# The order of all steps on five engines, with other PSUM banks and dummy transposes, in a fused transformer block

**Profiler page.** The page is one execution under the profiler, slowest core; times in us unless marked ns, Lnnn a source line. Parts: engine busy times, 40 slices in busy tenths (PEclk is TensorE's granted clock), DMA queues, the critical chain, the costliest instruction groups (busy, mean ns, idle before and its releaser), DMA issues.

```text
span 247.1 us, 5980 instructions; the slowest of 8 cores (242.6 to 247.1 us)
## 1 busy us (share of the span) xinstructions
PE 225.7 (91%) x2077; PEld 189.5 (77%) x2077; DVE 206.4 (84%) x389; ACT 154.0 (62%) x311; POOL 166.6 (67%) x222
## 2 busy tenths in 40 slices
...
PEclk9999999869999999999995999999889998899999
...
## 3 DMA queue, kind: packets, MB, share of 16 engines
...
## 4 chain that ended last, share of the span: by engine, by line
PE 32%; DVE 26%; POOL 16%; issue 10%; DMA 9%; ACT 5%; SPq 1%; POOLq 0%; DVEq 0%; ACTq 0%
DVE maxima L1007 7%; PE psum L96 4%; POOL h L651 4%; PE psum L1431 4%; PE psum L98 4%; PE psum L97 4%; PE psum L1514 3%; DVE rounded L87 3%; PE psum L1336 3%; DMA region<-in_xT 3%; DMA probs<-in_w_tok 3%; PE psum L1447 3%; PE psum L1350 2%; PE psum L1308 2%; POOL region L646 2%
## 5 line engine op out<-in xcount | busy, mean ns | idle before, releaser
L1007 DVE TENSOR_REDUCE maxima<-psum 128x2 f32<-128x648 f32 (+2 forms) x56 | 44.8, 842 | 2.7 <-PE psum L1336 1.4
L1233 ACT ACTIVATE probs<-psum 128x648 f32<-128x648 f32 (+2 forms) x64 | 39.1, 656 | 8.1 <-PE psum L1350 5.2
L96 PE MATMUL psum<-gate_up,rounded 128*128 128x512 f32 (+3 forms) x90 | 34.5, 383 | 1.6 <-DVE rounded L91 1.2
L882 POOL TENSOR_SCALAR_AFFINE_SELECT probs<-probs 128x256 f32<-128x256 f32 (+2 forms) x64 | 33.6, 552 | 1.2 <-ACT probs L1233 1.1
L98 PE MATMUL psum<-gate_up,rounded 128*128 128x512 f32 (+3 forms) x90 | 32.2, 358 | 0.0
L97 PE MATMUL psum<-gate_up,rounded 128*128 128x512 f32 (+3 forms) x90 | 32.1, 357 | 0.0
L1156 ACT ACTIVATE rounded<-psum 128x384 fp32r<-128x384 f32 (+2 forms) x49 | 20.3, 449 | 17.0 <-PE psum L1308 16.9
L96 PE MATMUL psum<-rounded 128*128 128x256 f32 (+2 forms) x82 | 26.3, 321 | 0.0
L1514 PE MATMUL psum<-rounded 128*128 128x256 f32 x187 | 25.2, 290 | 0.0
L97 PE MATMUL psum<-rounded 128*128 128x256 f32 (+2 forms) x82 | 24.6, 300 | 0.0
L98 PE MATMUL psum<-rounded 128*128 128x256 f32 (+2 forms) x82 | 24.6, 300 | 0.0
...
## 6 DMA issues: line engine op xcount, KB each, us to landing
...
```

The lines of the kernel that those rows point to most:

```text
L96: pe.matmul(dst, a[0], b[0], start=start, stop=False)
L882: pool.affine_select(out=at, in_=at, compare_op=ALU.is_ge, fill=0.0, base=0, pattern=[[0, nh], [1, rows]], channel_multiplier=-1).then_inc ...
L1007: dve.tensor_reduce(to[:, :, at // 2:(at + nh) // 2], src, AX.X, ALU.max).then_inc(max_done.sem, 1)
L1233: act.activation(dst, pair(step)[0:rows, :, 0:nh // HALVES * w], ACT.Exp, scale=SCALE).then_inc(exp_done.sem, 1)
```

**Starting point.**

| | PE | DVE | ACT | POOL |
|---|---|---|---|---|
| busy, us | 225.7 | 206.4 | 154.0 | 166.6 |
| share of the span | 91% | 84% | 62% | 67% |
| instructions | 2077 | 389 | 311 | 222 |

**Reference program.**

```python
h = patches(x) @ W.T + b                      # 196 rows
h = concatenate([h, txt], axis=1)             # + 128 rows = 324
h = h + attention(layernorm(h))               # 16 heads, causal softmax, Wq Wk Wv Wo
u = layernorm(h)
gate, y = q4(u) @ q4(w_gate).T, q4(u) @ q4(w_up).T      # 256 -> 704
h = h + q4(silu(gate) * y) @ q4(w_down).T               # 704 -> 256

def q4(x):   # blocks of 16 along the last dimension
    scale = maximum(max(abs(block)) / 6.0, 1e-12)
    return GRID[searchsorted(MID, abs(block / scale))] * sign(block) * scale
```

**Patch.** The five lists are replaced. Every step of before is in the new lists, on the same engine, exactly once; only the order, the banks, and the dummy transposes differ. There were 15 `warm` steps with 51 transposes in all, and there are 23 with 93, beside the 33 at the start, which stay. No code outside the lists changes. The core of the diff is the end of the lists:

```diff
 PE_ORDER = [
...
-    (("gu", 1, 1), (6,)), (("neg", 3, 1), (5,)), (("gu", 1, 2), (4,)), (("turnback", 2, 1), (2,)),
-    (("turnback", 2, 0), (7,)), (("xT", 2), (3,)), (("gu", 1, 0), (0,)), (("xT", 3), (1,)), (("attend", 3, 1), (2,)),
...
-    (("gu", 10, 0), (1,)), (("gu", 10, 2), (0,)), (("warm", 10, 1), (7,)), (("dn", 6), (7,)), (("hT", 8, 1), (6,)),
-    (("hT", 8, 0), (1,)), (("dn", 7), (0,)), (("hT", 9, 0), (4,)), (("warm", 11, 2), (5,)), (("warm", 12, 4), (5,)),
-    (("hT", 9, 1), (5,)), (("dn", 8), (1,)), (("warm", 13, 4), (6,)), (("hT", 10, 0), (6,)), (("hT", 10, 1), (5,)),
-    (("dn", 9), (4,)), (("dn", 10), (5,)), (("warm", 14, 13), (4,)),
+    (("max", 3, 1, 12, 4), (0, 1)), (("turn", 2, 1), (2,)), (("gu", 1, 0), (3,)), (("gu", 1, 1), (2,)),
+    (("gu", 1, 2), (7,)), (("turnback", 2, 1), (6,)), (("neg", 3, 1), (2,)), (("turnback", 2, 0), (0,)),
...
+    (("dn", 2), (3,)), (("warm", 7, 10), (2,)), (("warm", 8, 5), (2,)), (("warm", 9, 2), (2,)), (("gu", 7, 1), (2,)),
...
+    (("gu", 9, 0), (0,)), (("gu", 10, 2), (2,)), (("dn", 5), (7,)), (("warm", 12, 5), (6,)), (("warm", 13, 1), (4,)),
+    (("warm", 14, 1), (4,)), (("gu", 10, 0), (4,)), (("hT", 7, 1), (6,)), (("warm", 15, 1), (0,)),
+    (("hT", 7, 0), (0,)), (("gu", 10, 1), (1,)), (("dn", 6), (3,)), (("hT", 8, 0), (1,)), (("warm", 16, 5), (2,)),
+    (("warm", 17, 7), (2,)), (("hT", 8, 1), (2,)), (("dn", 7), (0,)), (("hT", 9, 0), (2,)), (("warm", 18, 8), (5,)),
+    (("warm", 19, 7), (5,)), (("hT", 9, 1), (1,)), (("dn", 8), (5,)), (("hT", 10, 0), (2,)), (("hT", 10, 1), (4,)),
+    (("dn", 9), (1,)), (("dn", 10), (0,)), (("warm", 20, 1), (1,)), (("warm", 21, 7), (1,)), (("warm", 22, 6), (1,)),
 ]
 DVE_ORDER = [
...
-    ("hT", 6, 1), ("hT", 6, 0), ("h", 9, 1), ("h", 9, 0), ("h", 9, 2), ("m scale", 9, 0), ("m q", 8), ("hT", 7, 1),
-    ("dn", 5), ("hT", 7, 0), ("m scale", 9, 1), ("h", 10, 1), ("h", 10, 0), ("m scale", 10, 0), ("h", 10, 2),
-    ("m q", 9, 0), ("m y", 10, 0), ("m scale", 10, 1), ("m q", 9, 1), ("m y", 10, 1), ("m t", 10, 0), ("hT", 8, 1),
-    ("hT", 8, 0), ("m q", 10, 0), ("m t", 10, 1), ("m out", 10, 0), ("m q", 10, 1), ("hT", 9, 1), ("m out", 10, 1),
-    ("hT", 9, 0), ("dn", 6), ("dn", 7), ("dn", 8), ("hT", 10, 0), ("hT", 10, 1), ("dn", 9), ("dn", 10),
+    ("h", 9, 1), ("hT", 6, 1), ("m scale", 9, 0), ("m q", 8), ("h", 9, 2), ("hT", 6, 0), ("m scale", 9, 1),
+    ("hT", 7, 1), ("dn", 5), ("h", 10, 2), ("h", 10, 1), ("h", 10, 0), ("m scale", 10, 0), ("hT", 7, 0),
+    ("m y", 10, 0), ("m q", 9, 0), ("m q", 9, 1), ("hT", 8, 1), ("m scale", 10, 1), ("m y", 10, 1), ("hT", 8, 0),
+    ("m t", 10, 0), ("m t", 10, 1), ("m q", 10, 0), ("m q", 10, 1), ("hT", 9, 0), ("m out", 10, 0), ("m out", 10, 1),
+    ("hT", 9, 1), ("dn", 6), ("dn", 7), ("hT", 10, 1), ("hT", 10, 0), ("dn", 8), ("dn", 9), ("dn", 10),
 ]
...
 POOL_ORDER = [
...
-    ("m y", 3), ("m t", 3), ("m y", 4), ("m out", 3), ("m t", 4), ("x2 root", 3), ("m out", 4), ("m y", 5),
-    ("x2 y", 3), ("m t", 5), ("x2 out", 3), ("m out", 5), ("m y", 6), ("m t", 6), ("m y", 7), ("m out", 6),
+    ("exp", 3, 2, 0), ("exp", 3, 2, 2), ("exp", 3, 2, 1), ("x2 out", 2), ("m y", 3), ("m out", 2), ("m t", 3),
+    ("m y", 4), ("m out", 3), ("m t", 4), ("x2 root", 3), ("m out", 4), ("m y", 5), ("x2 y", 3), ("m t", 5),
+    ("x2 out", 3), ("m out", 5), ("m y", 6), ("m y", 7), ("m t", 6), ("m out", 6), ("m t", 7), ("m y", 8),
...
 ]
```

More of the change, by code:

```diff
@@ L204 @@
 PE_ORDER = [
[L205 to L254, removed]
@@ L260 @@
-    (("exp", 3, 0, 1), (4, 5)), (("exp", 3, 0, 0), (6, 7)), (("exp", 3, 0, 2), (0, 1)), (("gu", 3, 0), (3,)),
-    (("proj", 2, 0), (2,)), (("proj", 2, 1), (4,)), (("exp", 3, 3, 1), (6, 7)), (("exp", 3, 3, 2), (0, 1)),
[3 rows of a table removed]
-    (("exp", 3, 2, 1), (6, 7)), (("exp", 3, 2, 0), (4, 5)), (("exp", 3, 2, 2), (2, 3)), (("attend", 3, 3), (1,)),
-    (("gu", 4, 0), (6,)), (("hT", 1, 1), (7,)), (("gu", 4, 2), (4,)), (("attend", 3, 2), (5,)), (("hT", 1, 0), (2,)),
-    (("gu", 4, 1), (3,)), (("turn", 3, 0), (5,)), (("turn", 3, 2), (1,)), (("turn", 3, 1), (7,)), (("dn", 1), (0,)),
[13 rows of a table removed]
+    (("first",), (0, 1)), (("tok", 1, 0), (2,)), (("warm", 0, 3), (3,)), (("warm", 1, 2), (3,)),
@@ new lines @@
+    (("tok", 1, 1), (3,)), (("tok", 2, 1), (0,)), (("xnT", 0, 0), (1,)), (("xnT", 0, 1), (2,)), (("tok", 2, 0), (3,)),
+    (("qk", 0, 2), (1,)), (("qk", 0, 3), (2,)), (("qk", 0, 1), (4,)), (("v", 0, 0), (1,)), (("qk", 0, 0), (2,)),
+    (("v", 0, 1), (5,)), (("v", 0, 2), (4,)), (("tok", 3, 0), (6,)), (("xnT", 1, 0), (7,)), (("xnT", 1, 1), (1,)),
+    (("bias",), (0,)), (("tok", 3, 1), (3,)), (("wturn", 0), (2,)), (("v", 1, 1), (4,)), (("wturn", 1), (7,)),
+    (("v", 1, 2), (0,)), (("qk", 1, 1), (1,)), (("qk", 1, 0), (3,)), (("v", 1, 0), (2,)), (("qk", 1, 2), (4,)),
@@ new lines @@
+    (("max", 0, 2, 0, 2), (6, 7)), (("max", 0, 1, 4, 4), (0, 1)), (("max", 0, 0, 8, 8), (2, 3)),
+    (("max", 0, 1, 8, 4), (6, 7)), (("max", 0, 1, 0, 4), (0, 1)), (("qk", 1, 3), (5,)), (("max", 0, 2, 6, 2), (2, 3)),
+    (("max", 0, 2, 2, 2), (6, 7)), (("max", 0, 2, 4, 2), (0, 1)), (("max", 0, 0, 0, 8), (2, 3)),
+    (("xnT", 2, 1), (5,)), (("max", 0, 2, 14, 2), (6, 7)), (("wturn", 2), (4,)), (("xnT", 2, 0), (0,)),
+    (("max", 0, 2, 8, 2), (2, 3)), (("warm", 2, 5), (1,)), (("warm", 3, 2), (1,)), (("wturn", 3), (1,)),
@@ new lines @@
+    (("neg", 0, 0), (5,)), (("qk", 2, 0), (0,)), (("max", 0, 2, 12, 2), (6, 7)), (("max", 0, 2, 10, 2), (4, 5)),
+    (("max", 0, 1, 12, 4), (2, 3)), (("qk", 2, 1), (0,)), (("qk", 2, 2), (6,)), (("qk", 2, 3), (7,)),
+    (("exp", 0, 1, 0), (4, 5)), (("max", 1, 2, 10, 2), (2, 3)), (("max", 1, 2, 6, 2), (0, 1)),
+    (("exp", 0, 1, 3), (6, 7)), (("exp", 0, 0, 3), (2, 3)), (("exp", 0, 1, 2), (4, 5)),
+    (("max", 1, 2, 12, 2), (6, 7)), (("wturn", 4), (0,)), (("neg", 0, 1), (1,)), (("exp", 0, 1, 1), (2, 3)),
@@ new lines @@
+    (("max", 1, 1, 0, 4), (4, 5)), (("exp", 0, 0, 1), (6, 7)), (("max", 1, 0, 8, 8), (2, 3)),
+    (("exp", 0, 0, 2), (0, 1)), (("exp", 0, 0, 0), (4, 5)), (("max", 1, 2, 4, 2), (6, 7)), (("attend", 0, 1), (2,)),
+    (("max", 1, 2, 2, 2), (4, 5)), (("exp", 0, 3, 3), (6, 7)), (("exp", 0, 3, 1), (0, 1)),
+    (("max", 1, 0, 0, 8), (2, 3)), (("exp", 0, 3, 2), (6, 7)), (("max", 1, 2, 0, 2), (4, 5)),
+    (("max", 1, 1, 4, 4), (0, 1)), (("wturn", 5), (2,)), (("exp", 0, 3, 0), (6, 7)), (("attend", 0, 0), (3,)),
@@ new lines @@
+    (("exp", 0, 2, 3), (0, 1)), (("max", 1, 1, 12, 4), (6, 7)), (("exp", 0, 2, 2), (4, 5)),
+    (("exp", 0, 2, 1), (0, 1)), (("exp", 0, 2, 0), (2, 3)), (("neg", 1, 0), (6,)), (("v", 2, 0), (7,)),
+    (("max", 1, 1, 8, 4), (4, 5)), (("max", 1, 2, 8, 2), (0, 1)), (("v", 2, 2), (6,)), (("wturn", 6), (2,)),
+    (("v", 2, 1), (3,)), (("xnT", 3, 1), (0,)), (("xnT", 3, 0), (1,)), (("attend", 0, 3), (4,)),
+    (("attend", 0, 2), (2,)), (("exp", 1, 1, 3), (4, 5)), (("exp", 1, 0, 2), (0, 1)), (("turn", 0, 1), (2,)),
@@ new lines @@
+    (("turn", 0, 0), (7,)), (("max", 1, 2, 14, 2), (0, 1)), (("exp", 1, 1, 1), (4, 5)), (("exp", 1, 0, 1), (2, 3)),
+    (("turn", 0, 2), (6,)), (("qk", 3, 2), (7,)), (("exp", 1, 0, 3), (0, 1)), (("exp", 1, 1, 2), (4, 5)),
+    (("turnback", 0, 1), (6,)), (("turnback", 0, 0), (2,)), (("qk", 3, 1), (3,)), (("qk", 3, 0), (6,)),
+    (("max", 2, 2, 0, 2), (0, 1)), (("max", 2, 2, 2, 2), (4, 5)), (("proj", 0, 0), (2,)), (("neg", 1, 1), (3,)),
+    (("qk", 3, 3), (6,)), (("exp", 1, 1, 0), (0, 1)), (("exp", 1, 0, 0), (4, 5)), (("max", 2, 2, 6, 2), (2, 3)),
@@ new lines @@
+    (("proj", 0, 1), (7,)), (("max", 2, 1, 4, 4), (0, 1)), (("max", 2, 1, 0, 4), (4, 5)),
+    (("max", 2, 0, 0, 8), (2, 3)), (("attend", 1, 1), (7,)), (("max", 2, 2, 4, 2), (0, 1)),
+    (("exp", 1, 3, 1), (4, 5)), (("attend", 1, 0), (6,)), (("exp", 1, 2, 0), (2, 3)), (("max", 2, 2, 12, 2), (0, 1)),
+    (("wturn", 7), (7,)), (("exp", 1, 2, 3), (4, 5)), (("neg", 2, 0), (6,)), (("exp", 1, 2, 1), (2, 3)),
+    (("max", 2, 2, 10, 2), (0, 1)), (("max", 2, 0, 8, 8), (4, 5)), (("exp", 1, 3, 3), (6, 7)),
@@ new lines @@
+    (("exp", 1, 3, 0), (2, 3)), (("exp", 1, 3, 2), (0, 1)), (("max", 2, 2, 8, 2), (6, 7)), (("exp", 1, 2, 2), (4, 5)),
+    (("max", 2, 1, 8, 4), (2, 3)), (("max", 2, 1, 12, 4), (0, 1)), (("max", 2, 2, 14, 2), (6, 7)),
+    (("attend", 1, 3), (4,)), (("exp", 2, 1, 1), (2, 3)), (("exp", 2, 1, 2), (0, 1)), (("attend", 1, 2), (5,)),
+    (("exp", 2, 0, 0), (6, 7)), (("exp", 2, 1, 3), (2, 3)), (("wturn", 8), (4,)), (("v", 3, 1), (0,)),
+    (("exp", 2, 1, 0), (2, 3)), (("exp", 2, 0, 1), (6, 7)), (("turn", 1, 1), (1,)), (("turn", 1, 0), (5,)),
@@ new lines @@
+    (("turn", 1, 2), (2,)), (("wturn", 9), (3,)), (("v", 3, 2), (4,)), (("exp", 2, 0, 2), (6, 7)),
+    (("neg", 2, 1), (1,)), (("v", 3, 0), (2,)), (("turnback", 1, 1), (3,)), (("turnback", 1, 0), (1,)),
+    (("attend", 2, 1), (0,)), (("exp", 2, 0, 3), (4, 5)), (("max", 3, 0, 8, 8), (6, 7)),
```

(73 more changed lines are left out.)

94 lines of the change are left out of this document (42 added, 52 removed), and 77 rows, old and new, of tables (ACT_ORDER, DVE_ORDER, PE_ORDER, POOL_ORDER).

**Outcome.** New time over old: 0.9474, so faster.

| | before | after |
|---|---|---|
| time, median of 4 runs, us | 249.49 | 235.79 |
| ratio, 95% interval | | 0.9474 (0.9403 to 0.9544) |
| span of the slowest core, us | 247.1 | 234.7 |
| mean granted clock of the cores | 0.959 to 0.993 | 0.993 to 1.000 |
| busy us: PE, DVE, ACT, POOL | 225.7, 206.4, 154.0, 166.6 | 221.8, 192.4, 154.3, 160.4 |

The change saves 13.7 us, 5.3%. The engines have the same steps as before, yet DVE is busy 14.0 us less and POOL 6.2 us less. The profiled execution of after took 236.53 us.

A forecast was written before the change was run, and what follows sets the result against it. The prediction took no single engine as the bound: the chain hops between engines, so step order decides the waits. Its terms -2.2 - 1.0 + 0.3 gave about -3 us, so 246.5 us, between 241.5 and 251.

The forecast's parts named there:

- The kind of cause: What a new order can remove is DVE held up by POOL, in MLP scale and rounding steps; 2.2 us gain.
- half as removed, and half of that as lying on the path: 2.2 us: MLP scale and rounding steps: of 8.9 us DVE excess, 4.4 us removed, half of that shortening the chain.
- 8.9 us of excess: DVE time in the MLP's L931 and L1093 above their unhindered durations, 6.0 + 2.9 us.
- the two terms: DVE excess in the MLP: small scale step L931 6.0 us, rounding step L1093 2.9 us.
- The clock term: Granted clock dips to 0.8 and 0.9 in several slices; more dummy transposes may lift it, at most about 1 us.
- The price of the dummies: 42 added transposes cost 5.7 us of PE, but most fill waits or stand at the end; 0.3 us charged.
- the fourteen that stand after the last down projection: Added dummy transposes placed where PE has nothing more to do, so part of the reason for charging only 0.3 us.
- The way to the other side: Serial tail: two or three DVE waits behind POOL, dummies delaying transposes, give 253 us; slower by over 1% had chance 0.15.

**Why the prediction was right or wrong.**

The main cause of the 13.7 us (249.49 to 235.79 us) is that the new order lets DVE and GpSimd (POOL) get in each other's way less often. Many steps of both work on SBUF at the same time, and where they collide, one of them waits inside its own instruction. The new order shortened these instructions without changing them: DVE is busy 192.4 us in place of 206.4, POOL 160.4 in place of 166.6. It was shown by writing four colliding DVE steps of the old order as reductions with one SBUF input (the factor 1/6 and the rounding constant are left out). The old order then took 230.6 and 231.5 us, ratio 0.925, with no step moved, and the new order with the same edit stayed at 235.9 and 236.1 us. With these steps freed in both, the new order is the slower one by 5 us, so its lead is its lead in collisions, as far as these four steps stand for them. What then holds the new order at 236 us is not shown. Some 4 of the 13.7 us reached the time by way of the clock, as is worked out below.

**The kind of cause was right.** The prediction named DVE held up by POOL as what a new order can remove. It did not name POOL held up by DVE, which is the other half of the same mechanism.

**The step that failed is the size, "half as removed, and half of that as lying on the path: 2.2 us".** The prediction had estimated 8.9 us of excess in two DVE forms of the MLP, the small scale step (L931, 128x44) and the rounding (L1093, 128x704), and took 4.4 us of it as removed. Of that excess 9 x (0.348 - 0.215) + 9 x (0.898 - 0.83) = 1.8 us were left in the new order, so about 7 us were removed, four fifths and not half. For the share on the path, the chain of the old order that ended last holds these instances of the two forms (start, us, what):

```profile
151.94 1.69 DVE m_long L931
165.13 0.57 DVE m_long L931
187.31 2.03 DVE region L1093
195.47 1.27 DVE m_long L931
212.89 2.08 DVE region L1093
```

Over the 0.19 and 0.83 us of unhindered ones that is 3.0 + 2.5 = 5.4 us, six tenths of 8.9. So "half on the path" was near, and these two forms make an estimated 4.2 us in place of 2.2 (four fifths and six tenths of 8.9). The larger part was put at nothing:

- The two other rounding steps (L1079, L1089) were left out. Together they fell from 25.4 to 19.5 us of DVE; one form of L1079 took 1568 ns before and 1019 after.
- Only waits of DVE were counted. DVE also holds POOL: four masks (L882) took 3.81 us beside DVE's rounding steps and 1.73 us elsewhere, and over a core the masks fell from 35.1 to 31.7 us in the new order, and to 30.0 in the old order with the three rounding steps on one input. POOL feeds ACT and DVE in the MLP, and it held 16% of the chain of the old order, so its waits reach the end too.
- The part of the clock, below, was put at 1.0 us and measured about 4.

By these estimates 5 to 6 us are left for the first two; how they divide is not separated.

That the 13.7 us come so near to the 14.0 us that DVE was less busy is no rule: in the new order the one-input edit took 3.9 us off DVE and 4.9 us off POOL, and no time. There PE already held 53% of the chain (32% in the old order).

**The weights of the two terms do not hold.** The prediction gave the small scale step 6.0 us and the two-input step L1093 2.9 us. With the scale alone freed of its waits, the old order took 245.4 us in its best run and 249.6 to 252.3 us in three more, beside 247.5 to 249.5 us. L931 fell by 7.8 us of DVE, and the three rounding steps rose by 3.0 us (L1093 from 1149 to 1507 ns on average), so part of the wait moved there. With the three rounding steps alone freed it took 232.5 to 234.0 us, ratio 0.936. The difference is in POOL: it stayed at 166.5 us busy in the first case and fell to 156.2 us in the second. A long wait of a tiny instruction is easy to see, but it does not hold POOL for long; the wide two-input steps wait and hold. L1093 was not freed by itself, so its own term stays unmeasured.

**The clock term, 1.0 us for more dummies, had the wrong cause and was too small.** The clock did rise, from 0.959 to 0.993 up to 0.993 to 1.000. But the new order without any of its 93 dummies took 236.3 us at 0.985 to 1.000, and the old order with 93 dummies took 253.3 us at 0.946 to 0.972 on six cores and 0.868 and 0.872 on two. The clock rose in the old order, dummies unchanged, when the four DVE steps stopped colliding (0.993 to 1.000). So it follows from a PE that waits less. The trace fits: on the slowest core of the old order the granted clock stood at 0.50, which is the lower level of 1.2 GHz, in four stretches, 20.5 us in all, and ahead of three of them PE had just been idle for 1.0 to 2.0 us (an idle stretch of 1.2 us at 198.7 us had no such fall behind it). How much time the clock gives back is read from cores at an equal mean clock. Of the old order and then of the new, a core at 0.993:

```profile
core 1: 242.6 us, clock 0.993
```

```profile
core 2: 234.7 us, clock 0.993
```

Some 8 us are there at an equal mean clock. At a clock of 1.000, six readings of a core in the repeated runs of the old order have spans of 240.2 to 242.1 us (median 241.4), and 29 of the new order 230.2 to 233.5 us (median 232.0). So about 9.4 of the 13.7 us stand without any help of the clock, and the other 4 are what the slowest cores of the old order lost at the lower one.

**The price of the dummies, 0.3 us, holds** in the new order, as far as the runs can tell: 235.8 us with them, 236.3 us without. In the old order it does not: 93 in place of 51 made it 1.1% slower (0.4 to 1.8%). The prediction also eased the price by the fourteen that stand after the last down projection; thirteen stood there before too, so 41 of the 42 added ones stand elsewhere.

**The way to the other side, waits behind POOL moved to the tail and 253 us, did not come.** The last tiles gained too: the last rounding of tile 10 ended at 222.8 us in place of 234.7, and the last exponentials of image 3 at 160.8 in place of 169.1 (medians of the cores). The gain was 3.4 us when the maxima of image 0 ended (55.4 in place of 58.8), and grew through attention and the MLP to about 8 and 12 us at these two places, as that of a cause spread over the whole kernel does.
